# A causal attention stage regrouped: scores from plain tokens with centred contexts, the layer norm's root as scale of the exponential, gathers ahead, groups of four tiles

**Profile.** How to read it: one execution, slowest core, us unless ns; L and a number is a source line. 1 busy time by engine, 2 the same in 40 slices (tenths; PEclk the granted TensorE clock), 3 DMA queues, 4 the chain that set the end, 5 groups by cost and what they waited for, 6 DMA issues and landing times.

```text
span 561.6 us, 9520 instructions
## 1 busy us (share of the span) xinstructions
PE 415.8 (74%) x2518; PEld 347.8 (62%) x2518; DVE 387.1 (69%) x1668; ACT 336.9 (60%) x614; POOL 357.5 (64%) x256
## 2 busy tenths in 40 slices
PE   4959877169999034768857787888897778779864
PEld 2757766148999024657636675777676556667754
DVE  3558767102232125977789999999999999999980
ACT  2354553211222033565448888899888899888885
POOL 5227777710000547742249988888988888998883
PEclk9788698559999555555768999888989999998899
DMA  7980001016663101100000000000000000000000
GB/s 204 323 228 25 24 29 39 28 57 195 195 195 107 44 23 38 39 28 0 4 6 11 20 14 14 19 9 19 19 19 9 19 9 19 19 19 9 19 5 15
DMA packets 42415, 29.68 MB, mean 53 GB/s; under 512 B 4155, under 2 KB 38555, under 8 KB 42395
## 3 DMA queue, kind: packets, MB, share of 16 engines
q1 hardware_dynamic: 38539, 22.85, 13.9%
q0 software_dynamic: 2624, 6.30, 3.3%
q10 hardware_dynamic: 1232, 0.31, 0.3%
HBM read 18.95 MB, written 8.39 MB: 49 GB/s over the span
## 4 chain that ended last, share of the span: by engine, by line
DVE 23%; POOL 20%; PE 16%; ACT 12%; issue 7%; DMA 2%; POOLq 1%; DVEq 1%; ACTq 0%; SPq 0%
POOL arena_sb L485 13%; DVE picked_sb L1346 9%; ACT arena_sb L680 6%; PE bank L880 6%; PE bank L890 5%; ACT L680 3%; POOL yg_sb L448 3%; DVE bank L1308 2%; DVE first_sb L1305 2%; POOL slots L416 1%; PE bank L934 1%; POOL rstd_sb L366 1%; DVE bn_sb L1052 1%; DVE best_sb L1334 1%; POOLq L79 1%
## 5 line engine op out<-in xcount | busy, mean ns | idle before, releaser
L485 POOL TENSOR_TENSOR arena_sb<-arena_sb,picked_sb 128x2192 f32<-128x2192 f32 x32 | 154.4, 4847 | 30.8 <-DVE picked_sb L1346 23.7
L1346 DVE SCALAR_TENSOR_TENSOR picked_sb<-arena_sb,best_sb,bank 128x36 f32<-128x36 f32 (+1 forms) x256 | 107.8, 494 | 1.2
L990 PE MATMUL bank<-ident_sb,arena_sb 128*128 128x128 f32 (+1 forms) x512 | 71.8, 300 | 36.0 <-DVE arena_sb L1359 33.0
L990 PEld LDWEIGHTS bank<-ident_sb,arena_sb 128*128 128x128 f32 (+1 forms) x512 | 65.2, 166 | 41.2 <-issue 28.9
L477 POOL TENSOR_TENSOR arena_sb<-near_sb,sim_y_sb 128x1536 f32<-128x1536 f32 x32 | 87.7, 2762 | 1.4 <-DVE near_sb L1313 1.4
L680 ACT ACTIVATE arena_sb<-arena_sb,bsum_sb 128x548 f32<-128x548 f32 x128 | 85.7, 740 | 1.2 <-POOL arena_sb L485 0.8
L674 ACT ACTIVATE arena_sb<-arena_sb 128x2192 f32<-128x2192 f32 x32 | 65.3, 2041 | 0.2
L511 ACT ACTIVATE xn_sb<-x_all_sb,nb_sb,rstd_sb 128x128 f32<-128x128 f32 (+1 forms) x64 | 25.5, 480 | 38.2 <-POOL nb_sb L367 29.9
L981 PE MATMUL bank<-w_down_t_sb,h_sb 128*128 128x128 f32 x256 | 35.6, 284 | 15.8 <-DVE x_all_sb L1365 15.1
L445 POOL CAST made_row_sb<-gather_row_sb 128x4 uint32<-128x4 f32 (+1 forms) x8 | 1.5, 188 | 71.2 <-DMA made<-arena_sb 70.8
L981 PEld LDWEIGHTS bank<-w_down_t_sb,h_sb 128*128 128x128 f32 x256 | 32.0, 196 | 19.3 <-issue 19.3
(11 more groups left out here) (167 smaller groups left out, 928.1 us busy)
## 6 DMA issues: line engine op xcount, KB each, us to landing
w_sb<-w SPq DMA_DIRECT2D x32, 256.0 KB, 3.2
x_all_sb<-x SPq DMA_DIRECT2D x8, 256.0 KB, 2.9
slots<-arena_sb POOLq DMA_DIRECT2D x4, 512.0 KB, 8.3
arena_sb<-slots SPq DMA_DIRECT2D x16, 128.0 KB, 3.0
made<-arena_sb SPq DMA_DIRECT2D x16, 128.0 KB, 1.9
xt_sb<-x_t_sb SPq DMA_DIRECT2D x32, 64.0 KB, 1.8
out<-x_all_sb SPq DMA_DIRECT2D x32, 64.0 KB, 1.6
ctx_t_sb<-ctx_t SPq DMA_DIRECT2D x8, 154.0 KB, 3.6
```

What stands on the lines that cost most here:

```text
L485: pool.tensor_tensor(pp[p][:, :, :], pp[p][:, :, :], picked[p][:, :, :], ALU.mult).then_inc(weighed, 1)
L990: ins = pe.matmul(bank[4 * p][0:n, c * P:(c + 1) * P], pp[p][:, h, c * P:c * P + n], ident[:, :], is_transpose=True, start=h == 0, stop=h ...
L1346: ins = dve.scalar_tensor_tensor(out=picked[p][:, h, lo:hi], in0=vv[p][:, h, lo:hi], scalar=best[p][:, h, TOP - 1:TOP], in1=scores, op0=AL ...
```

**Old kernel.**

| | before |
|---|---|
| median of 3 runs | 562.79 us |
| the profiled execution: time, span | 563.48 us, 561.6 us |
| granted TensorE clock, mean | 0.842 |
| busy: TensorE matmul | 415.8 us (74%) |
| busy: VectorE | 387.1 us (69%) |
| busy: GpSimd | 357.5 us (64%) |
| busy: ScalarE | 336.9 us (60%) |
| GpSimd issue of a gather (L448), x32 | 30.9 us busy, 965 ns each |
| ScalarE normalise (L511), x64 | 25.5 us busy, 480 ns each |
| GpSimd root (L366) of 8 columns, x8 | 13.4 us busy, 1674 ns each |

**Computes.**

```python
def _layernorm(x, axis=-1, eps=1e-05):
    m = jnp.mean(x, axis=axis, keepdims=True)
    v = jnp.var(x, axis=axis, keepdims=True)
    return (x - m) / jnp.sqrt(v + eps)

# x: (32, 128, 128), ctx_1024: (32, 77, 128)
x = x + _L0_xattn_ref(_layernorm(x), ctx_1024, ...)      # 16 heads, strided keys
x = x + _L0_ffn_ref(_layernorm(x), Wg, w1, w2)           # 16 experts, top 1, capacity 256:
#   gathered = expert_out[idx, min(loc, C - 1)]
#   combined = gathered * (gates_s * valid)[:, None]
# the second attention:
def _L1_xattn_ref(query, key, value):
    d = query.shape[-1]
    scores = jnp.einsum('bqd,bkd->bqk', query, key) * d ** (-0.5)
    tril = jnp.tril(jnp.ones((query.shape[1], key.shape[1]), dtype=bool))
    scores = jnp.where(tril, scores, -jnp.inf)
    attn = jax.nn.softmax(scores, axis=-1)
    return jnp.einsum('bqk,bkd->bqd', attn, value)
x = x + _L1_xattn_ref(_layernorm(x), ctx_1024, ctx_1024)
x = x + _L1_ffn_ref(_layernorm(x), ...)                  # dense part and product keys, top 8 of 64 x 64
```

**Patch.** The normalised token is (x - mean) * rstd. Since the contexts are centred over their 128 features once (five matmuls with the matrix centre between the first attention and the experts, copied back over ctx_t), the product of the plain token with the centred context is the score without rstd: centre is the identity less 1/D in every element, so it takes the mean off. The root comes in as the exponential's scale per row, with D ** -0.5 folded in, and the maximum is multiplied by it to make the bias. Gathers go to a buffer of all 32 tiles (made_x, in the space of picked) after one copy of all indices. The unit is a group of four tiles throughout, eight groups, written out without loops. The removed functions that are long stand in the kernel above and are left out of the diff. The statistics of a group have two buffers. The normalise for the last stage moves from VectorE to ScalarE, that of the last group too, which on TensorE and ScalarE stands among the first steps of the last stage.

```diff
-        made_row = [sb(f"made_row{p}", [P, BT], U32) for p in two]
+        made_row = sb("made_row", [P, NT], U32)
...
-        picked = [sb(f"picked{p}", [P, HP, WIDE]) for p in two]
+        picked_all = sb("picked", [P, 2, HP * WIDE])
+        picked = [picked_all[:, p, :].rearrange("p (h w) -> p h w", h=HP) for p in two]
+        made_x = picked_all[:, :, :].rearrange("p o w -> p (o w)")[:, 0:NT * D].rearrange("p (n d) -> p n d", n=NT)
...
+        ctx_row = ctx_t[:, :, :].rearrange("p n k -> p (n k)")
+        pieces = [(lo, min(lo + 512, NT * TK)) for lo in range(0, NT * TK, 512)]
...
+            pool.tensor_copy(made_row[:, :], gather_row[:, :]).then_inc(made_row_ready, 1)
+
+            def gathers(g):
+                for n in range(g * BT, g * BT + BT):
+                    pool.indirect_dma_start(out=made_x[:, n, :], out_offset=None, in_=a["made"],
+                                            in_offset=bass.IndirectOffsetOnAxis(ap=made_row[:, n:n + 1], axis=0)
+                                            ).then_inc(gathered[g], 16)
+
+            def roots2(g):
+
+                p = g % 2
+                pool.wait_ge(cstat2_ready, g + 1)
+                if g >= 2:
+                    pool.wait_ge(cexp_ready, g - 1)
+                step(pool.tensor_scalar(cve2[p][:, :], cmv2[p][:, :, 1], EPS, float(D), ALU.add, ALU.mult))
+                pool.tensor_tensor(cscale[p][:, :], cve2[p][:, :], minus_half[:, 0:BT], ALU.pow).then_inc(crstd2_ready, 1)
+
+            def roots3(g):
+                p = g % 2
+                pool.wait_ge(cstat3_ready, g + 1)
+                if g >= 2:
+                    pool.wait_ge(cxh_ready, g - 1)
+                step(pool.tensor_scalar(cve3[p][:, :], cmv3[p][:, :, 1], EPS, None, ALU.add))
+                step(pool.tensor_tensor(crstd[p][:, :], cve3[p][:, :], minus_half[:, 0:BT], ALU.pow))
+                step(pool.tensor_tensor(cnb[p][:, :], cmv3[p][:, :, 0], crstd[p][:, :], ALU.mult))
+                pool.tensor_scalar(cnb[p][:, :], cnb[p][:, :], -1.0, None, ALU.mult).then_inc(crstd3_ready, 1)
+
             for p in two:
                 pool.wait_ge(y_out[p], 16 + 16 * (NE // 2))
...
+            hold(pool, made_row_ready, 1)
+            gathers(0)
+            gathers(1)
+            roots2(0)
+            gathers(2)
+            roots2(1)
+            gathers(3)
+            for g in range(NB - 4):
+                roots3(g)
+                roots2(g + 2)
+                gathers(g + 4)
+            for g in range(NB - 4, NB):
+                roots3(g)
+                if g + 2 < NB:
+                    roots2(g + 2)
...
+            for n, (lo, hi) in enumerate(pieces):
+                act.wait_ge(cc_mm, n + 1)
+                copy(cc_ready, ctx_row[:, lo:hi], bank[(0, 2, 3, 4, 6)[n]][:, 0:hi - lo])
...
+            def tokens_out(g):
+                act.wait_ge(cxnt_mm, g + 1)
+                if g >= 2:
+                    act.wait_ge(csc_mm, g - 1)
+                copy(cxnt_ready, xn_t[g % 2][:, :, :], bank[4 * (g % 2)][:, :].rearrange("p (b t) -> p b t", b=BT))
+
+            def exps(g):
+                p = g % 2
+                act.wait_ge(cbias_ready, g + 1)
+                if g >= 2:
+                    act.wait_ge(x3_ready, g - 1)
+                for t in range(BT):
+                    ins = act.activation(sc[p][:, t, :], sc[p][:, t, :], ACT.Exp, bias=cbias[p][:, t:t + 1],
+                                         scale=cscale[p][:, t:t + 1], accum_out=csum[p][:, t:t + 1])
+                ins.then_inc(cexp_ready, 1)
+
+            def probabilities_out(g):
+                act.wait_ge(cpt_mm, g + 1)
+                if g >= 2:
+                    act.wait_ge(co_mm, g - 1)
+                copy(cpt_ready, p_t[g % 2][:, :, :], bank[4 * (g % 2) + 2][0:TK, :].rearrange("p (b t) -> p b t", b=BT))
+
+            def last_tokens(g):
+                act.wait_ge(crstd3_ready, g + 1)
+                if g >= 2:
+                    act.wait_ge(xt3_mm, g - 1)
+                normalise(g * BT, xh[g % 2], crstd[g % 2], cnb[g % 2], cxh_ready)
+
+            def last_tokens_out(g):
+                act.wait_ge(xt3_mm, g + 1)
+                copy(xt3_ready, x3_t[:, g * BT:g * BT + BT, :],
+                     bank[4 * (g % 2) + 3][:, :].rearrange("p (b t) -> p b t", b=BT))
+
+            tokens_out(0)
+            exps(0)
+            tokens_out(1)
+            probabilities_out(0)
+            exps(1)
+            tokens_out(2)
+            probabilities_out(1)
+            for g in range(NB - 2):
+                last_tokens(g)
+                exps(g + 2)
+                if g + 3 < NB:
+                    tokens_out(g + 3)
+                last_tokens_out(g)
+                probabilities_out(g + 2)
+            last_tokens(NB - 2)
+            last_tokens_out(NB - 2)
...
             similarities(0, 0)
             similarities(0, 1)
+            last_tokens(NB - 1)
+            last_tokens_out(NB - 1)
             hidden(0, 0)
             hidden(0, 1)
-            last_tokens_out(NI - 1)
...
+            for n, (lo, hi) in enumerate(pieces):
+                pe.matmul(bank[(0, 2, 3, 4, 6)[n]][:, 0:hi - lo], centre[:, :], ctx_row[:, lo:hi],
+                          start=True, stop=True).then_inc(cc_mm, 1)
             pe.wait_ge(z_ready, 2)
+            pe.wait_ge(cc_ready, len(pieces))
...
+            def tile(n):
+                return x_all[:, n, :]
+
+            def tokens_t(g):
+                pe.wait_ge(x2_ready, g + 1)
+                if g >= 2:
+                    pe.wait_ge(cxnt_ready, g - 1)
+                for t in range(BT):
+                    ins = pe.transpose(bank[4 * (g % 2)][:, t * P:(t + 1) * P], tile(g * BT + t), ident[:, :])
+                ins.then_inc(cxnt_mm, 1)
+
+            def scores(g):
+                p = g % 2
+                pe.wait_ge(cxnt_ready, g + 1)
+                if g >= 2:
+                    pe.wait_ge(cmax_ready, g - 1)
+                for t in range(BT):
+                    ins = pe.matmul(bank[4 * p + 1][:, t * TK:(t + 1) * TK], xn_t[p][:, t, :], ctx_t[:, g * BT + t, :],
+                                    start=True, stop=True)
+                ins.then_inc(csc_mm, 1)
+
+            def probabilities_t(g):
+                p = g % 2
+                pe.wait_ge(cexp_ready, g + 1)
+                if g >= 2:
+                    pe.wait_ge(cpt_ready, g - 1)
+                for t in range(BT):
+                    ins = pe.transpose(bank[4 * p + 2][0:TK, t * P:(t + 1) * P], sc[p][:, t, :], ident[:, :])
+                ins.then_inc(cpt_mm, 1)
+
+            def attention(g):
+                p = g % 2
+                pe.wait_ge(cpt_ready, g + 1)
+                if g >= 2:
+                    pe.wait_ge(xt3_ready, g - 1)
+                for t in range(BT):
+                    ins = pe.matmul(bank[4 * p + 3][:, t * D:(t + 1) * D], p_t[p][:, t, :], ctx_nat[:, g * BT + t, :],
+                                    start=True, stop=True)
+                ins.then_inc(co_mm, 1)
+
+            def last_tokens_t(g):
+                p = g % 2
+                pe.wait_ge(x3_ready, g + 1)
+                pe.wait_ge(cxh_ready, g + 1)
+                for t in range(BT):
+                    ins = pe.transpose(bank[4 * p + 3][:, t * P:(t + 1) * P], xh[p][:, t, :], ident[:, :])
+                ins.then_inc(xt3_mm, 1)
+
+            tokens_t(0)
+            scores(0)
+            tokens_t(1)
+            probabilities_t(0)
+            scores(1)
+            for g in range(NB - 1):
+                attention(g)
+                if g:
+                    last_tokens_t(g - 1)
+                if g + 2 < NB:
+                    tokens_t(g + 2)
+                probabilities_t(g + 1)
+                if g + 2 < NB:
+                    scores(g + 2)
+            attention(NB - 1)
+            last_tokens_t(NB - 2)
...
+            pe.wait_ge(cmax_ready, NB)
             keys(FIRST)
             for p in two:
                 scores(FIRST, p)
-            pe.wait_ge(xt3_ready, 1 + 2 * (NI - 1))
             for p in two:
                 up(FIRST, p)
-            tokens_t(NI - 1, last=True)
-            pe.wait_ge(xt3_ready, 1 + NB)
-            pe.wait_ge(x3_ready, 1 + NB)
+            last_tokens_t(NB - 1)
+            pe.wait_ge(xt3_ready, NB)
...
-            def combine(i, p):
-                dve.wait_ge(gathered[p], 16 * BT * i + 16 * BT)
-                for t in range(BT):
-                    ins = dve.scalar_tensor_tensor(out=x_tile(i, p, t), in0=yg[p][:, t, :], scalar=gate[:, tile(i, p, t)],
-                                                   in1=x_tile(i, p, t), op0=ALU.mult, op1=ALU.add)
+            def tile(n):
+                return x_all[:, n, :]
+
+            def combine(g):
+                dve.wait_ge(gathered[g], 16 * BT)
+                for n in range(g * BT, g * BT + BT):
```

(143 more changed lines are left out.)

66 lines of the change are left out of this document (15 added, 51 removed).

**Estimate beforehand.** It took a serial chain to fill the middle stage before, and GpSimd's queue of gathers and roots to bind after. 11 us behind the last gather plus 4 us at the first weighing gave about 15 us: 548 us, range 543 to 554.

**Outcome.** The edit saved 3.5% of the run time.

| | before | after |
|---|---|---|
| median | 563.15 us (4 runs, 561.74 to 568.69) | 544.01 us (4 runs, 542.8 to 546.12) |
| profiled execution: time, span | 563.48, 561.6 us | 544.86, 543.1 us |
| granted TensorE clock, mean | 0.842 | 0.868 |
| busy: TensorE matmul | 415.8 us | 419.0 us |
| busy: VectorE | 387.1 us | 376.5 us |

The ratio is 0.9646, with a 95% interval of 0.9573 to 0.9719: the kernel is 3.5% faster, by 19.1 us in the medians and 18.5 us in the two spans. TensorE, ScalarE and GpSimd were busy for longer than before and VectorE for 10.6 us less, so work taken away is not where most of the time came from.

What follows compares the result with a forecast made beforehand.

Steps and rivals of the forecast that it cites:

- GpSimd's queue sets the pace up to the last gather: Middle stage: GpSimd's gathers, 1.26 us apart, and the roots between them bind; a group takes 8 to 9 us.
- The last gather goes out at 245 us, no earlier than before: End of GpSimd's gather queue: 185 + 40 for gathers + 20 for roots = 245 us, against 244.40 us before.
- Behind the last gather one group's chain, about 20 us to the first search: Middle stage's end: one group's chain replaces two full rounds; last stage begins at 265 to 266 us instead of 276.86.
- two full rounds followed the last gather before: Middle stage of the kernel before: two full rounds of chain follow the last gather; the gain was expected there.
- The last normalise out of VectorE's way brings 3 to 4 us: Start of last stage: normalise no longer precedes VectorE's first picks, so the first weighing comes another 3 to 4 us earlier.
- The normalise and its place between root and transpose: Middle stage's serial chain: the normalise pass before the scores goes, with its place between root and transpose; no separate size.
- The wait of both half rounds for each other: Middle stage, rounds of eight tiles: the two half rounds no longer wait for each other; no separate size.
- The coupling that the prediction named as its way to a slower kernel: In-order queues: GpSimd's root waiting for attention holds gathers, these hold VectorE; over 11.5 us a group, about 570 us; slower 0.03.

**Why the time fell, and where the prediction was right and wrong.**

The main cause is that less of the attention is left over when GpSimd issues its last gather: that of 12 tiles and not of 16. The last gather itself moved by only 2.7 us. Up to the last stage's first similarity search it then took 21.5 us and not 32.1, that is 7.2 us instead of 8.0 for the attention of each four tiles, so of the 10.6 us by which this stretch fell, four tiles fewer are 8.0 us and the faster pace the other 2.6. The timelines of six kernels show it (times in us):

| kernel | last gather issued | tiles whose attention begins after it | from there to the last stage's first similarity search | per four tiles |
|---|---|---|---|---|
| before | 244.40 | 16 | 32.1 | 8.0 |
| changed | 241.74 | 12 | 21.5 | 7.2 |
| before, with plain tokens alone | 243.57 | 16 | 32.1 | 8.0 |
| changed, overlap undone | 250.93 | 12 | 30.8 | 10.3 |
| changed, normalise back, root a group ahead | 240.15 | 16 | 31.0 | 7.8 |
| changed, half of the gathers | 231.85 | 12 | 22.7 | 7.6 |

Two things make it. The attention follows its gathers more closely: the unit is four tiles, and VectorE takes its maximum ahead of the next unit's gathered rows, so the first attention begins at 203.26 us and not at 221.54. And the overlap on TensorE and ScalarE (transposes and scores of the next group ahead of this group's attention) keeps groups of four at the pace. With that order alone undone, and all else of the change kept, the first attention began even earlier, at 200.72 us, but a group took 10.72 us and not 8.47, and the kernel took 563.9 us beside 564.54 us of the kernel before (ratio 0.9987, 0.9961 to 1.0013). So the overlap is needed for the gain, but a missing overlap is not what bound the old rounds: there TensorE idled for 0.97 + 0.84 + 1.08 = 2.9 of 15.8 us, and four tiles took 7.9 us. No run changed the size of the unit or VectorE's order by itself, so the share of each is not shown.

- **The time: right.** Forecast 548 us in 543 to 554, measured 544.01. The gain was put at 15 us and was 19.1.
- **GpSimd's queue sets the pace up to the last gather, 8 to 9 us a group: right.** It was 8.47 us. With half of the gathers left out it went to 7.22 us and the kernel took 537.2 us (beside 565.06 for the kernel before; ratio 0.9516, and 0.9646 with all gathers).
- **The last gather goes out at 245 us, no earlier than before: mis-sized.** It went out at 241.74 us, and at 244.40 before. A root of four columns took 1.04 us. The six places where roots stand between two gathers took 2 x 2.55 + 4.66 + 3 x 4.56 = 23.4 us from issue to issue; without roots they would have been six of the other steps, 1.30 us each, 7.8 us. The ten roots thus added 15.6 us, where 18 to 22 had been taken.
- **Behind the last gather one group's chain, about 20 us to the first search: right in size, with less in it than there was.** It was 21.5 us, and 32.1 before. The last group did not run alone: its rows were added at 246.23 us, its root came at 252.23 and its attention at 257.22, behind the attention of two other groups. The forecast gave no prices for its steps, so that the total fits is in part luck. Its reading that two full rounds followed the last gather before was right: the 16 tiles.
- **The last normalise out of VectorE's way brings 3 to 4 us: right in the profiles.** The stretch from the first similarity search to GpSimd's first weighing in the last stage fell by 4.6 us; with that normalise put back, and ScalarE's copy with it, it was 14.8 us instead of 11.4 and the kernel took 547.13 us. By the ratios (0.9686 and 0.9646) that is some 2.3 us, with intervals that overlap. 1.2 us of the 4.6 stays unassigned.
- **The normalise and its place between root and transpose, first among what goes: a link of the chain, but not what held it.** The kernel before with plain tokens alone took 562.82 us beside 565.06 (ratio 0.996), 2.2 us, and its round stayed at 16.2 us. The old chain did run through root (253.38 us), normalise (255.56), ScalarE's copy of the last tokens (258.66) and transposes (259.77). But that copy needs TensorE's last transposes too, begun at 256.77, so without the normalise it could start only 0.8 us sooner. And in the first round the scores began 8.5 us earlier with plain tokens, at 199.68 us, while the attention began at 221.54 us in both, because VectorE's maximum waited behind the gathered rows of the next round.
- **The wait of both half rounds for each other, named second and without a price: nearer to the cause.** It is part of what held the first attention until 221.54 us.
- **What the plain tokens do bring.** They let a group's scores start before its root. With the normalise back in the overlapped order, and rows, statistics and root one group earlier, the pace was the same 8.47 us, but the first attention began at 210.74 us instead of 203.26, and the kernel took 552.79 us beside 564.54. With the normalise back, a group's transposes moved behind the probabilities of the one before, and the root not moved ahead, a group took 13.58 us and the kernel 588.47 us: slower than before the change. The coupling that the prediction named as its way to a slower kernel (over 11.5 us a group) is real; the changed kernel stayed clear of it.
- **So the gain is not a sum of parts:** plain tokens alone brought 2.2 us, everything but the overlap 0.6 us (nothing that can be measured), the overlap with the normalise kept 11.8 us, the whole change 19.1 us. Whether the normalise with a better order than the ones tried could come nearer to 544 us was not tried; nor was a kernel in rounds of eight with overlap or with VectorE's maximum ahead of the next rows.

The Trainium skill, page Perfetto Trace Analysis, section Identifying Performance Opportunities, says to optimise the most-contended engine first; for TensorE it goes not by the matmuls' busy share but by the share of weight loads and the work done. In 31.2 us behind the last gather of before, TensorE's weight loads were busy 23.29 us and VectorE 21.65, at a granted clock of 0.54, so no engine stands out, and TensorE's work did not shrink (matmuls 419.0 us in all, 415.8 before). The same section's advice to look for what ends each gap, and to make that start sooner, fits: VectorE's gap of 9.32 us ahead of the first maximum ended on the next round's gather.

**What to carry to other kernels.**

When a stage is a chain over five engines, write down for each engine's fixed order which step of the next unit stands behind which step of this one, and sum the shortest loop through all orders; that loop (16 us a round of eight here, 10.7, 13.6 or 8.5 us a group of four) sets the pace. Then count the units that are still to come when the slowest feeder, here the gathers, is done: they are the tail, and a smaller unit that follows its gathers closely leaves fewer. Taking a step off the chain brings little if another way to the same wait is nearly as long: follow what ends a wait back to what held that in turn. A slow step can stay if it is issued one unit earlier, but here that put the first attention 7.5 us later, and the delay stayed to the end.

**What the runs showed of the hardware.**

An exponential of 128 x 77 with its scale from a tile took 437 ns (median of 32), and 344 ns with only its bias from a tile. The Trainium skill, page ScalarE: Activation LUTs, section What ACT_TABLE_LOAD costs, gives about 93 ns for each pointer operand and 280 ns + 0.833 ns an element with one; an estimate by it comes to 437 and 344 ns, and the trace agrees. The root on GpSimd took 1.04 us for four columns and 1.67 us for eight, so one of eight is 0.4 us cheaper than two of four.
